# Second attention's first unit prepared in the projection's stage, loads three units ahead, rows of maxima in two transfers

### Which function is being tuned?

```python
q = rope(src @ Wq)              # 16 heads of 16, T = 1024 tokens
k = rope(src @ Wk_c @ Wk)
v = src @ Wv_c @ Wv
attn = softmax(einsum('bhqd,bhkd->bhqk', q, k) / sqrt(16), axis=-1)
sa = einsum('bhqk,bhkd->bhqd', attn, v) @ Wo
x = rmsnorm(src + sa, norm1_w)
...                             # shared and routed experts on x
```

### Which lines change?

- f2 has a set of ready tiles as f1 has: the projection's stage (`ffn_project`) now loads unit 0 (the six main transfers from the SyncE and ScalarE queues, the rest from GpSimd's), runs its first pass and maxima, sends the rows of maxima, and runs 6 of the 16 first-pass steps of unit 1. Units 1 and 2 are loaded by SyncE behind unit 0. Constant rows are set by GpSimd, and the unit's values are loaded straight from DRAM.
- In `ffn_attend` with ready tiles (now f1 and f2) the loads run three units ahead, not five. The whole batch's values are loaded from ScalarE's queue. TensorE waits for the identity at its first transpose only, and VectorE copies the identity at step 2 of unit 0.
- The rows of maxima go in two transfers of two rows per unit, not four of one. In `front` they are issued by ScalarE right behind its copy, the identity is copied ahead of the first side step, and the transpose of the maxima stands later in the round.

```diff
--- before.py
+++ after.py
@@ -119,14 +119,14 @@
...
-def first_units(nc, tag, ctx):
+def first_units(nc, tag, ctx, mains, query_tokens):
...
-    return {"qs": [sb(f"ready_qs{i}", [P, 2, T], BF16) for i in range(2)],
-            "ks": [sb(f"ready_ks{i}", [P, 2, T], BF16) for i in range(2)],
-            "va": sb("ready_va", [P, T // P, 2, 32]), "pm": sb("ready_pm", [P, 2, T // P, 2])}
+    return {"qs": [sb(f"ready_qs{i}", [P, 2, query_tokens], BF16) for i in range(mains)],
+            "ks": [sb(f"ready_ks{i}", [P, 2, T], BF16) for i in range(mains)],
+            "va": sb("ready_va", [P, T // P, 2, 32]), "pm": sb("ready_pm", [P, 2, query_tokens // P, 2])}
@@ -151,9 +151,8 @@
...
     for h in range(2):
-        for part in range(2):
-            at, n = ROWS[h] + MAXIMA + part, (2 * h + part) * QT
-            yield q[at:at + 1, 1], neg[n:n + QT]
+        at, n = ROWS[h] + MAXIMA, 2 * h * QT
+        yield q[at:at + 2, 1], neg[n:n + 2 * QT]
@@ -214,7 +213,6 @@
...
         steps += [("tile", n) for n in tiles(r - 23)]
-        steps += [("maxima", 0)] * (SIDES - 1 in sides(r - 1))
         steps += [("project", t) for t in tiles(r - 16)]
@@ -226,6 +224,7 @@
...
         steps += [("side", j) for j in sides(r, 3)]
+        steps += [("maxima", 0)] * (SIDES - 1 in sides(r - 1))
         steps += [("largest", 0)] * (SIDES - 1 in sides(r))
@@ -378,18 +377,12 @@
...
-            def store_maxima(_):
-                wait_read(sp, ("max", 0))
-                for dst, a in maxima_rows(ready["qs"][0], sneg, QT):
-                    sp.dma_start(dst, a).then_inc(side_rows, 16)
-
             go({"project": lambda t: store_group(t // K4) if t % K4 == K4 - 1 else None, "norm2": store_source,
...
                 "split": lambda m: store_parts(m, ((1, mid_ready), (2, lo_ready))), "values": store_values, "fetch": fetch})
-            store_maxima(0)
             sp.wait_ge(rest_in, 6 * 16)
             sp.wait_ge(va_in, 2 * 16)
-            sp.wait_ge(side_rows, 4 * 16)
+            sp.wait_ge(side_rows, 2 * 16)
             sp.wait_ge(src_out, NG * 16)
@@ -557,6 +550,9 @@
...
                 nc.scalar.copy(sneg[:, :], bank(x)[0:4 * QT, 0:P // 2].bitcast(BF16)).then_inc(act_read, 1)
+                wait_read(act, x)
+                for dst, a in maxima_rows(ready["qs"][0], sneg, QT):
+                    act.dma_start(dst, a).then_inc(side_rows, 16)
@@ -676,6 +672,8 @@
...
                 n, x = j % SIDES, ("side", j)
+                if j == 0:
+                    nc.vector.tensor_copy(identb[:, :], ident[:, :]).then_inc(identb_ready, 1)
                 wait_made(dve, x)
@@ -684,7 +682,6 @@
...
                 nc.vector.tensor_reduce(of_heads, ready["pm"][:, :, :, :], AX.X, ALU.max, negate=True).then_inc(side_largest, 1)
-                nc.vector.tensor_copy(identb[:, :], ident[:, :]).then_inc(identb_ready, 1)
                 dve.wait_ge(side_largest, 1)
@@ -833,7 +830,7 @@
...
-def ffn_project(nc, tag, x_d, src_d, qk_d, v_d, w, tokens, query_tokens):
+def ffn_project(nc, tag, x_d, src_d, qk_d, v_d, w, tokens, query_tokens, ready):
@@ -843,6 +840,11 @@
...
     KINDS = (0, 1, 2)
+    QT = query_tokens // P
+    SIDES, AHEAD = 4 * QT, 6
+    side_order = [("side", n) for n in range(SIDES + 2)] + [("max", 0)] + [("side", n) for n in range(SIDES + 2, SIDES + AHEAD)]
+    side_place = {x: n for n, x in enumerate(side_order)}
     with Phase(nc, tag + "_fp") as ph:
@@ -861,6 +863,10 @@
...
         v_ps = ps("v", [P, K4, C])
+        smx, spair = sb("smx", [P, 2 * QT]), sb("spair", [P, 2, 2, QT], BF16)
+        sneg, identb = sb("sneg", [4 * QT, P], BF16), sb("identb", [P, P], BF16)
+        side_banks = [tp[:, 0], tp[:, 1], pair_ps[1][:, 0], pair_ps[1][:, 1]]
@@ -874,8 +880,20 @@
...
         parts_out = sem("parts_out")
+        side_in, rest_in, va_in, side_rows = [sem(f"side_in{i}") for i in range(len(ready["qs"]))], sem("rest_in"), sem("va_in"), sem("side_rows")
+        side_made, side_read, side_neg = sem("side_made"), sem("side_read"), sem("side_neg")
+        side_largest, side_parts, ready_set, identb_ready = sem("side_largest"), sem("side_parts"), sem("ready_set"), sem("identb_ready")
         block = ph.ctx.enter_context(nc.Block())
+        def side_bank(x):
+            return side_banks[side_place[x] % 4]
+        def load_main(eng, u, part):
+            for n, (dst, a) in enumerate(main_rows(ready["qs"][u], ready["ks"][u], qk_d, u, query_tokens)):
+                if n // 3 in part:
+                    eng.dma_start(dst, a).then_inc(side_in[u], 16)
@@ -913,18 +931,31 @@
...
             store_parts(1)
+            store_parts(2)
             store_values(0)
-            store_parts(2)
             store_values(1)
+            sp.wait_ge(parts_out, NP * 96)
+            load_main(sp, 0, (0,))
+            sp.wait_ge(side_in[0], 6 * 16)
+            for u in range(1, len(ready["qs"])):
+                load_main(sp, u, (0, 1))
             for i in range(2):
                 sp.wait_ge(src_out[i], 16)
-                sp.wait_ge(val_out[i], 16)
-            sp.wait_ge(parts_out, NP * 96)
+            for s in side_in[2:]:
+                sp.wait_ge(s, 6 * 16)
+            sp.wait_ge(rest_in, 6 * 16)
+            sp.wait_ge(va_in, 2 * 16)
+            sp.wait_ge(side_rows, 2 * 16)
...
             pool.wait_ge(consts, 1)
+            nc.gpsimd.memset(ready["va"][:, :, :, :], 0.0).then_inc(ready_set, 1)
+            pool.wait_ge(ready_set, 1)
+            nc.gpsimd.memset(ready["va"][:, :, :, DH:DH + 1], 1.0).then_inc(ready_set, 1)
+            pool.wait_ge(ready_set, 2)
@@ -943,10 +974,29 @@
...
+            def set_rows(u):
+                for n, rows in enumerate(rows_of_ones(ready["ks"][u])):
+                    nc.gpsimd.memset(rows, 1.0).then_inc(ready_set, 1)
+                    pool.wait_ge(ready_set, 2 + 2 * u + n + 1)
+            set_rows(0)
+            set_rows(1)
             power(0)
             power(1)
+            pool.wait_ge(rstd_ready, 2)
+            for u in range(2, len(ready["ks"])):
+                set_rows(u)
             for m in range(NP - 1):
                 low(m)
+            pool.wait_ge(parts_out, NP * 96)
+            for dst, a in rest_rows(ready["qs"][0], ready["ks"][0], qk_d, 0, query_tokens):
+                pool.dma_start(dst, a).then_inc(rest_in, 16)
+            for s in val_out:
+                pool.wait_ge(s, 16)
+            pool.wait_ge(side_in[0], 6 * 16)
+            for h in range(2):
+                pool.dma_start(ready["va"][:, :, h, 0:DH], v_d[0:T, h * DH:(h + 1) * DH].rearrange("(k p) d -> p k d", p=P)
+                               ).then_inc(va_in, 16)
@@ -1006,6 +1056,26 @@
...
             low(2)
+            dve.wait_ge(ident_in, 16)
+            nc.vector.tensor_copy(identb[:, :], ident[:, :]).then_inc(identb_ready, 1)
+            def side(n):
+                j, x = n % SIDES, ("side", n)
+                dve.wait_ge(side_made, side_place[x] + 1)
+                nc.vector.tensor_reduce(ready["pm"][:, j % 2, j // 4, j // 2 % 2:j // 2 % 2 + 1], side_bank(x), AX.X,
+                                        ALU.max).then_inc(side_read, 1)
+            for n in range(SIDES):
+                side(n)
+            dve.wait_ge(side_read, SIDES)
+            of_heads = smx[:, :].rearrange("p (h q) -> p h q", h=2)
+            nc.vector.tensor_reduce(of_heads, ready["pm"][:, :, :, :], AX.X, ALU.max, negate=True).then_inc(side_largest, 1)
+            dve.wait_ge(side_largest, 1)
+            nc.vector.tensor_copy(spair[:, :, 0], of_heads).then_inc(side_parts, 1)
+            dve.wait_ge(side_parts, 1)
+            nc.vector.tensor_tensor(spair[:, :, 1], of_heads, spair[:, :, 0], ALU.subtract).then_inc(side_parts, 1)
+            for n in range(SIDES, SIDES + AHEAD):
+                side(n)
@@ -1049,6 +1119,13 @@
...
                 values(1, r)
+            act.wait_ge(parts_out, NP * 96)
+            load_main(act, 0, (1,))
+            act.wait_ge(side_made, side_place["max", 0] + 1)
+            nc.scalar.copy(sneg[:, :], side_bank(("max", 0))[0:4 * QT, 0:P // 2].bitcast(BF16)).then_inc(side_neg, 1)
+            act.wait_ge(side_neg, 1)
+            for dst, a in maxima_rows(ready["qs"][0], sneg, QT):
+                act.dma_start(dst, a).then_inc(side_rows, 16)
@@ -1108,6 +1185,35 @@
...
+            def side_free(n):
+                if n < 4:
+                    return
+                x = side_order[n - 4]
+                if x[0] == "max":
+                    pe.wait_ge(side_neg, 1)
+                else:
+                    pe.wait_ge(side_read, x[1] + 1)
+            pe.wait_ge(srcT_lo_ready, 2)
+            pe.wait_ge(multiplied, 4 * 2)
+            pe.wait_ge(ready_set, 2 + 2 * len(ready["ks"]))
+            for n, x in enumerate(side_order):
+                side_free(n)
+                if x[0] == "max":
+                    pe.wait_ge(side_parts, 2)
+                    pe.wait_ge(identb_ready, 1)
```

(77 more changed lines are left out.)

### What does the profiler show before the change?

One profiled execution on the slowest core, in us unless ns is written; L12 is line 12 of the kernel. 1 busy time (PEld: TensorE's weight loads), 2 busy tenths in 40 slices (PEclk: granted clock), 3 DMA queues, 4 the chain that ended last, 5 costly groups with the idle time before them and its releaser, 6 DMA issues. The chain is left out here.

```text
span 2290.8 us, 33919 instructions; the slowest of 8 cores (2265.2 to 2290.8 us)
## 1 busy us (share of the span) xinstructions
PE 1964.4 (86%) x12162; PEld 1235.2 (54%) x12162; DVE 1534.6 (67%) x3217; ACT 1022.3 (45%) x1526; POOL 809.7 (35%) x943
## 2 busy tenths in 40 slices
PE   5899967999999999996748999999759999638868
PEld 5798732223333233323628888898647777412256
DVE  5887777899999999991753545454336775546533
ACT  3344535777777777775522222222123221116620
POOL 4356764323322112100451424233335542156210
PEclk9988888999999999997858999999959999759979
DMA  4013643223212112104431100100040000243110
GB/s 124 1 60 107 183 122 101 77 62 85 75 37 58 55 39 58 33 2 132 147 127 44 43 22 28 36 22 29 14 128 23 28 19 10 82 125 110 47 39 10
DMA packets 118591, 145.74 MB, mean 64 GB/s; under 512 B 24344, under 2 KB 93208, under 8 KB 117786
## 3 DMA queue, kind: packets, MB, share of 16 engines
q1 hardware_dynamic: 95258, 107.05, 15.6%
q0 software_dynamic: 23168, 36.53, 5.7%
HBM read 94.15 MB, written 49.03 MB: 62 GB/s over the span
## 5 line engine op out<-in xcount | busy, mean ns | idle before, releaser
L1374 ACT ACTIVATE f_fa_probs<-f_fa_score 128x1024 f32<-128x1024 f32 x576 | 562.6, 1024 | 228.2 <-PE f_fa_score L1515 225.6
L1417 DVE TENSOR_REDUCE f_ready_pm<-f_fa_ring 128x1 f32<-128x512 f32 x980 | 611.0, 682 | 34.3 <-PE f_fa_ring L1489 29.6
L1530 PE MATMUL f_fa_acc<-f_fa_probs,f_fa_va 128*32 128x512 f32 (+1 forms) x2112 | 257.4, 560 | 2.4 <-ACT f_fa_probs L1374 1.2
L1515 PE MATMUL f_fa_score<-f_fa_qs,f_fa_ks 64*128 64x512 bf16 (+1 forms) x1408 | 197.0, 383 | 34.8 <-issue 27.5
L1489 PE MATMUL f_fa_ring<-f_fa_ks,f_fa_qs 64*128 64x512 bf16 x704 | 178.5, 395 | 25.7 <-DMA f_fa_qs<-ffn_qk 19.4
L1489 PEld LDWEIGHTS f_fa_ring<-f_fa_ks,f_fa_qs 64*128 64x128 bf16 x704 | 50.9, 93 | 215.7 <-DVE f_ready_pm L1417 127.7
L2069 POOL TENSOR_TENSOR fe_hl<-fe_v,fe_hh 128x384 fp32r<-128x384 f32 x88 | 88.7, 1014 | 102.6 <-ACT fe_hh L2108 102.4
L1515 PE MATMUL f_fa_score<-f_ready_qs,f_ready_ks 64*128 64x512 bf16 (+1 forms) x896 | 122.4, 384 | 2.2 <-issue 1.5
L1515 PEld LDWEIGHTS f_fa_score<-f_fa_qs,f_fa_ks 64*128 64x128 bf16 (+1 forms) x1408 | 69.8, 95 | 98.6 <-issue 42.8
L2150 DVE SCALAR_TENSOR_TENSOR fe_acc<-fe_ex,fe_row,fe_acc 128x256 f32<-128x256 f32 x132 | 63.8, 483 | 87.2 <-PE fe_ex L2225 84.1
L1489 PE MATMUL f_fa_ring<-f_ready_ks,f_ready_qs 64*128 64x512 bf16 x404 | 100.4, 389 | 11.8 <-DMA f_fa_ident<-ident 8.5
(11 more groups left out here) (476 smaller groups left out, 4853.3 us busy)
## 6 DMA issues: line engine op xcount, KB each, us to landing
ffn_qk<-fr_parts SPq DMA_DIRECT2D x96, 128.0 KB, 2.4
f_fa_raw<-w POOLq DMA_DIRECT2D x20, 512.0 KB, 6.0
fe_row<-sorted_rows SPq DMA_DIRECT2D x11, 780.0 KB, 4.6
f_fa_ks<-ffn_qk SPq DMA_DIRECT2D x52, 128.0 KB
f_fa_values<-ffn_values SPq DMA_DIRECT2D x5, 1024.0 KB, 5.6
f_fa_qs<-ffn_qk SPq DMA_DIRECT2D x72, 64.0 KB
fr_x<-x SPq DMA_DIRECT2D x8, 512.0 KB, 6.5
after_linear<-fr_x SPq DMA_DIRECT2D x8, 512.0 KB, 4.0
```

The source lines that it names most:

```text
L1374: nc.scalar.activation(probs[n % 4][:, :, :], score[n % 2][:, :, :], ACT.Exp, scale=SCALE).then_inc(exp_done, 1)
L1417: nc.vector.tensor_reduce(pm[:, j % 2, j // 4, j // 2 % 2:j // 2 % 2 + 1], bank(x)[:, :], AX.X, ALU.max).then_inc(ring_read, 1)
L1515: mm = nc.tensor.matmul(score[n % 2][:, h], ks[u % NB][rows, part, k * P:(k + 1) * P], qs[u % NB][rows, part, queries], start=part == 0, s ...
L1530: mm = nc.tensor.matmul(acc[32 * s:32 * s + 32, :], va[u % NB][:, k, h, :], probs[n % 4][:, h, at:at + HQ], start=k == 0, stop=k == KT - 1)
```

### What were the times without the change?

| | |
|---|---|
| median of 3 runs | 2283.39 us (2282.97 to 2284.6) |
| the profiled execution's own time | 2292.53 us |
| its span, slowest core (core 0) | 2290.8 us |
| the other cores | 2265.2 to 2288.1 us |
| PE, DVE, ACT, POOL busy over the span | 86%, 67%, 45%, 35% |
| 2020 to 2034 us: PE busy, DMA share | 0.00 us of 14, 0.45 |
| 2034 to 2065 us: PE busy, granted clock | 18.98 us of 31, 0.50 |
| 2065 to 2164 us: PE busy, granted clock | 84.39 us of 99, 0.95 |

### What happened to the run time?

The kernel needs nearly the same time, 0.47% less.

The changed kernel takes 2272.91 us (median of five; before 2283.39), a ratio of 0.9953 with a 95% interval of 0.9939 to 0.9968. It is 10.5 us faster where 24 were forecast, outside the range of 2249 to 2270 us. The profiled execution of after took 2274.48 us; its slowest core is core 3.

A forecast was written before the change was run, and what follows sets the result against it. The prediction took waiting for transfers, not any engine's throughput, as the limit. It summed 12 us (last attention's start), 7 (its later units) and 5 (first attention's start) to 24 us less: 2259.5 us, range 2249 to 2270.

The forecast's parts named there:

- The later units of the last attention: Last attention after its start: two row transfers for four shorten the waits ahead of the second passes, about 7 us less.
- the strongest way to a slower kernel: Unit 0's loads no faster, projection held open past 2056, last attention stalling 1 to 2 us per unit: about 2287 us.
- The 7 us themselves: Last attention's seven second-pass waits, 11.6 us together: up to 1.4 us less each, less backlog at the longest; about 7 us.
- The last attention's start: Projection into last attention: unit 0's loads land about 2026.5 for 2034.6, second pass starts about 2047 for 2059.0; 12 us less.
- About 5 us at the first attention's start: End of `front`: the rows' wait for the store queue and the first matmul's for the identity leave the path; about 5 us.
- The rest of the first attention: First attention after its start: claimed to stay as it is, no gain or loss.

### Why was the prediction wrong?

The main cause first. A unit of the attention (two heads, eight steps) first needs its main rows: six transfers of q and k from DRAM, read by a first pass of matmuls that finds the maximum of each query; the maxima then go by small transfers into the query tile, and the second pass follows. The transfers of the main rows read each row twice through a source whose outermost dimension is 2, and they run on two of the 16 DMA engines: while they were alone in the core's queues the DMA share was 0.12 and the rate 42 GB/s, and each raised its semaphore twice on landing, where a plain transfer of the same rows raised it 16 times. A unit needed 14 to 16 us from the first issue to the first use. The last attention uses one unit up in about 12 us. With loads three units ahead, issued at step 5 of a unit and wanted at step 5 of the next, four first passes waited 7 to 8 us each, and units 2 to 5 took 19 to 21 us where they had taken 13 to 15. These four units took 25 us more than before (79.8 for 54.7), the other four 6.6 less, and so the last attention's loop grew by 18.4 us (111.9 to 130.4). With loads four units ahead the loop took 110.5 us and the kernel 2257.4; with the same bytes in plain transfers of 32 and 16 rows, at the lead of three, 100.4 and 2235.0 us.

The Trainium skill, page "DMA: Bandwidth & Descriptors", section "Why a DMA increments its semaphore by 16 and not by 1", states that a transfer uses the largest number of engines, up to 16, that divides the slowest dimension of both of its access patterns. By that rule a source with an outermost 2 gets two engines, and one with 32 or 16 gets 16; the share of 0.12 (two of 16 are 0.125), and the fall from 9.5 to 4.1 us between last issue and use, agree with it.

Point by point:

- The later units of the last attention: the forecast let only the row transfers change them, for 7 us less. This is the step that failed. The change also cut the lead of the loads from five units to three, and the sum took that for free; it named a stall of 1 to 2 us per unit only as the strongest way to a slower kernel. It was 6 to 8 us in four units, and the loop became 18.4 us longer. The signs stood in the trace of before: one pair of query loads took 3 to 7 us to issue behind other loads, and the last attention's first matmul came 14 us after its stage's first load.
- The 7 us themselves. Two row transfers for four, and nothing else changed in the kernel before, took 3.4 us off the last attention's loop; with the loads four units ahead they were worth 6.3 us there (116.9 to 110.6 on cores 4 to 7). In the kernel before the short waits lost most of their excess (a step of 2.0 to 2.2 us became one of 1.32), but the long ones, behind units 0 and 2, did not shrink (steps of 8.2 and 4.6 us became 9.3 and 4.9). Those end with the main rows ahead, as the landings say. In the trace of before, ahead of the last attention's first second pass, the four row transfers raised their semaphore 16 times on landing, eight times by 2053.6 and eight times from 2057.5 to 2058.9, and the pass began at 2059.0. Half of each transfer landed at once and half late, which fits two busy engines among its four. A transfer of two rows raised it only twice, so joining rows also leaves each transfer fewer engines; whether that is what made the long waits longer was not tried apart.
- The last attention's start: unit 0's loads were to land 8 us earlier and the second pass to start 12 us earlier. Measured from the projection's first load on the mean of the cores, the first matmul came 4.2 us earlier (60.5 to 56.3) and the first Exp 6.3 us (86.0 to 79.7). Taking the values' load out of the way helped little, since two engines were the limit: from the last issue to the first matmul it was still 9.5 us. The stage then waited for unit 2's rows as well, and the maxima for unit 1's. With plain transfers the way to the first Exp took 67.7 us, 18.3 less than before: the order was right, the time of the transfers was mis-sized.
- About 5 us at the first attention's start. Right: 10.6 to 6.5 us from the last store to the first Exp, 4.1 us.
- The rest of the first attention, put at nothing. It became 13.7 us shorter. Before, the maxima rows of unit 2 were ready at 384.7 but stood behind the main rows of later units in the same queue, were issued at 394.7 and used at 405.6, and unit 1 took 37.7 us. Of the 32 landings of their four transfers 24 were over by 399.0, and the last eight, two for each transfer, came from 404.6 to 405.5: the part of the delay that lies behind the issue again fits two busy engines. With three units ahead those loads come behind the rows, and unit 1 took 21.6. That lead alone, in the kernel before, fixed unit 1 (21.9 us) but made units 3, 9, 11, 17 and 25 wait for their main rows, and gained nothing (2288.8 us, ratio 1.0013). Only with two row transfers instead of four did it pay: both together, without anything in the last attention's start, took 2268.0 us, ratio 0.9932 (0.991 to 0.9953).

So the direction was right, and the sum came out at less than half, because one large gain (13.7 us, from the shorter lead together with the two row transfers) and one larger loss (18.4 us, from the same lead and the two engines) were missing from it. That the kernel became faster at all is in part luck: the gain that was put at nothing paid for most of the loss. The low clock in the waiting units is a result and not a cause: the granted clock was 0.79 to 0.82 in units 2 to 5 of after, and 1.00 in the same units once the rows came in time. It makes each wait dearer: the step behind a wait took 2.3 to 2.5 us, against 2.0 in the same place with the rows in time.

What stays open is why unit 9 of the first attention still took 26.0 us with a lead of three and two row transfers in the kernel before, while it took 21.6 in the full change. The store of the batch's result stands ahead of the load it waits for in both; leaving the store out or moving it was not tried. The traces show one difference. In the kernel before GpSimd's loads of the remaining rows kept their longer lead, and six of them were issued at 537.6 to 540.3, while these main rows were under way (531.2 to 551.3); in the full change they were issued at 529.4 to 532.1, ahead of them. Whether that is the cause is not shown. Plain transfers in the first attention, where the main rows still go in the old form, were not tried either.

### What carries over to other kernels?

Before shortening how far ahead loads run, measure one load from its first issue to its first use and set it against the time between its issue and its need; here 14 to 16 us stood against 12. If a transfer is slow while the DMA share is a small multiple of a sixteenth, look at the outermost dimension of its two sides before its size or its place in the queue. And a short transfer that the critical path waits for does not belong behind long ones: at a lead of five units the rows of maxima were issued 10 us after they were ready and landed another 11 us later, at a lead of three the loads themselves came too late, and in both the main rows held two engines, for 14 to 16 us a unit in the last attention. Another queue for the rows inside the attention was not tried; as a good half of their delay lay behind the issue, it need not be enough.

### What did the runs show of the hardware?

- A broadcasting load with an outermost dimension of 2 kept two of 16 DMA engines busy, at 42 GB/s in all; the same bytes as plain rows were in use 4.1 us after the last issue, not 9.5.
- The number of engines of a transfer can be counted in the trace, by how often it raises its semaphore on landing: twice for the broadcasting loads, 16 times for the plain ones, eight times for one row of maxima in the first attention and four times in the last, twice for two rows in one transfer.
- Small transfers behind the broadcasting loads landed late even when they were issued at once: 10.6 us from issue to use in the kernel with four units ahead, and in the kernel before two of a row's eight landings came 5.6 us or more after the other six.
- The time to issue depends on what is under way: a pair of query loads took 1.2 us to issue on SyncE's queue with no other load under way and 3 to 7 us behind several, and everything behind it, here the rows of maxima, was issued later by as much.
- Two small row transfers, not four, changed the first attention's loop by 16 us (708.9 to 692.8 on cores 4 to 7) where the loads were at their limit, and by 1.4 us (707.1 to 705.7) where they ran five units ahead. What a few tenths of a microsecond in a queue are worth depends on the slack of what stands behind them.
